# Two mixtures of experts on one core: the weighted sum of the two outputs moves into each mixture's own program

### Which function is being tuned?

```python
x = x + attention(layernorm(x))          # stage_attention
x = x + experts0(layernorm(x))           # mixture 0, Gelu, hidden 256, 8 experts, the best 2
x = x + graph_conv_and_lstm(layernorm(x))
x = x + experts1(layernorm(x))           # mixture 1, Relu, hidden 512, 8 experts, the best 2

# one mixture: for each row
w = softmax(top_k(x @ Wr + br, 2))       # w1, w2
out = w1 * expert_a(x) + w2 * expert_b(x)
```

### What does the change do?

`stage_fold` and `stage_combine` are gone; their loads, sums and stores stand as the last part of the experts' program, in the same block. SyncE, ScalarE and GpSimd wait for all sends (`all_sent_back`) where before only GpSimd did. The loads go into the memory of `made`, cut into eight buffers instead of four; the sums use the tiles `u`, the copied output the tile `back`, and PSUM two of the banks of `u`. One `recycle_semaphores` is left for the first mixture, after the sum, and none for the second. In the second mixture GpSimd's stores now follow its sends in one program.

```diff
+        NM, NT = 8, 4
+        def outputs(g):
+            at = g % NM * GT * 2 * P
+            return made[:, :, :].rearrange("p t n -> p (t n)")[:, at:at + GT * 2 * P].rearrange("p (k n) -> p k n", k=GT)
+        def all_sent_back(eng):
+            for i in range(NY):
+                eng.wait_ge(s[f"sent{i}"], len(range(i, SLOTS, NY)) * GT * 16)
         @block.sync
...
+            all_sent_back(sp)
+            for g in range(c.GROUPS):
+                if g >= NM:
+                    if affine:
+                        sp.wait_ge(s["both_in"], g - NM + 1)
+                    else:
+                        sp.wait_ge(s["first_in"], g - NM + 1)
+                        sp.wait_ge(s["second_in"], g - NM + 1)
+                sp.dma_start(outputs(g), pairs[:, g * GT:(g + 1) * GT, :]).then_inc(s[f"made_in{g % NM}"], 16)
         @block.gpsimd
...
-            for i in range(NY):
-                pool.wait_ge(s[f"sent{i}"], len(range(i, SLOTS, NY)) * GT * 16)
+            all_sent_back(pool)
+            if not affine:
+                for g in range(c.GROUPS):
+                    pool.wait_ge(s["out_ready"], g + 1)
+                    pool.dma_start(c.out[:, g * GN:(g + 1) * GN], back[:, g % NT, :]).then_inc(s[f"stored{g % NT}"], 16)
+                for i in range(NT):
+                    pool.wait_ge(s[f"stored{i}"], c.GROUPS // NT * 16)
         @block.tensor
...
+            if not affine:
+                pe.wait_ge(s["u_ready"], SLOTS * HC)
+                for g in range(c.GROUPS):
+                    turn_sums(g)            # the matmuls of stage_combine, into bank U_BANK + g % 2
         @block.scalar
...
+            if not affine:
+                act.wait_ge(s["ulo_ready"], SLOTS * HC)
+                all_sent_back(act)
+                for g in range(c.GROUPS + 1):
+                    if g < c.GROUPS:
+                        weigh_second(g)     # as in stage_combine
+                    if g:
+                        copy_out(g - 1)
         @block.vector
...
+            for g in range(c.GROUPS + 1):
+                if g < c.GROUPS:
+                    add_first(g)
+                if affine and g:
+                    dve.wait_ge(s["both_in"], g)
+                    group_stats(dve, c, g - 1)
+                if affine and g < c.GROUPS:
+                    add_second(g)
-def stage_fold(c, d, w1, w2):
...
-def stage_combine(c, d, w1, w2, out):
...
-def stage_mixture(c, d):
-        stage_experts(c, d, w1, w2)
-        recycle_semaphores(nc)
-        if d.layer == 0:
-            stage_fold(c, d, w1, w2)
-        else:
-            stage_combine(c, d, w1, w2, c.out)
-        recycle_semaphores(nc)
 def build(nc, ins, out):
...
             stage_mixture(c, c.scratch[0])
+            recycle_semaphores(nc)
             stage_row_stats(c, "norm2", False)
```

More of the change, by code:

```diff
@@ L1124, in fills, with stage_mixture @@
             yield self.rows[first:first + many, :].rearrange("(k p) n -> p k n", p=P), many // P
-def stage_experts(c, d, w1, w2):
+def stage_mixture(c, d):
     nc = c.nc
@@ L1182, in stage_experts @@
         passed, shift, place_f = (sb(n, [P, MOST]) for n in ("passed", "shift", "place_f"))
+        w1, w2 = sb("w1", [P, TILES]), sb("w2", [P, TILES])
         code_of = sb("code_of", [P, SLOTS])
@@ L1186, in stage_experts @@
         warm = sb("warm", [P, 1])
-        NX, NW, NY, UB = 4, 4, 8, 4
+        NX, NW, NY, UB, NM, NT = 4, 4, 8, 4, 8, 4
         rows = sbs("rows", [P, GT, ROW], n=NX)
@@ L1204, in stage_experts @@
                        "listed split_hi split_lo biases_out turned x_hi_ready x_lo_ready up u_ready uhi_ready ulo_ready down y_ready y_turned goal_ready to_ready back_ready raw_in0 raw_in1 table_out0 table_out1 "
-                       + " ".join(f"rows_in{i}" for i in range(NX)) + " " + " ".join(f"w_in{i}" for i in range(NW)))
-        s.update({n: nc.alloc_semaphore(f"{L}_{n}") for n in [f"went{i}" for i in range(len(PARTS))] + [f"sent{i}" for i in range(NY)]})
+                       + " ".join(f"rows_in{i}" for i in range(NX)) + " " + " ".join(f"w_in{i}" for i in range(NW))
+                       + " first_in second_in both_in out_ready " + " ".join(f"made_in{i}" for i in range(NM)))
+        s.update({n: nc.alloc_semaphore(f"{L}_{n}") for n in [f"went{i}" for i in range(len(PARTS))] + [f"sent{i}" for i in range(NY)]
+                  + [f"stored{i}" for i in range(NT)]})
         block = ctx.enter_context(nc.Block())
@@ L1224, in bias, with output @@
             return wt[j % NW][:, d.BIASES + at:d.BIASES + at + n].bitcast(F32)
+        pairs = d.made[0:2 * c.T, :].rearrange("(t p k) n -> p t (k n)", p=P, k=2)
+        def outputs(g):
+            at = g % NM * GT * 2 * P
+            return made[:, :, :].rearrange("p t n -> p (t n)")[:, at:at + GT * 2 * P].rearrange("p (k n) -> p k n", k=GT)
+        def output(g, k, which):
+            return outputs(g)[:, k, which * P:(which + 1) * P]
+        def all_sent_back(eng):
+            for i in range(NY):
+                eng.wait_ge(s[f"sent{i}"], len(range(i, SLOTS, NY)) * GT * 16)
         @block.sync
@@ L1415, in _, with turn_sums @@
                         turn_back(j - 2)
+            def turn_sums(g):
+                pe.wait_ge(s["first_in"], g + 1)
+                pe.wait_ge(s["second_in"], g + 1)
+                if g >= 2:
+                    pe.wait_ge(s["out_ready"], g - 1)
+                for k in range(GT):
+                    cs = slice(k * P, (k + 1) * P)
+                    pe.matmul(ps[:, U_BANK + g % 2, cs], u[g % 2][:, cs], c.ident[:, :], start=True, stop=False)
+                    m = pe.matmul(ps[:, U_BANK + g % 2, cs], u[2 + g % 2][:, cs], c.ident[:, :], start=False, stop=True)
+                m.then_inc(s["both_in"], 1)
+            if not affine:
+                pe.wait_ge(s["u_ready"], SLOTS * HC)
+                for g in range(c.GROUPS):
+                    turn_sums(g)
         @block.scalar
@@ L1480, in _, with weigh_second, copy_out @@
                     finish(j - 1)
+            def weigh_second(g):
+                act.wait_ge(s[f"made_in{g % NM}"], (g // NM + 1) * 16)
+                if g >= 2:
+                    act.wait_ge(s["both_in"], g - 1)
+                for k in range(GT):
+                    t = g * GT + k
+                    m = act.activation(u[2 + g % 2][:, k * P:(k + 1) * P], output(g, k, 1), ACT.Copy, scale=w2[:, t:t + 1])
+                m.then_inc(s["second_in"], 1)
+            def copy_out(g):
+                act.wait_ge(s["both_in"], g + 1)
+                if g >= NT:
+                    act.wait_ge(s[f"stored{g % NT}"], g // NT * 16)
+                act.copy(back[:, g % NT, :], ps[:, U_BANK + g % 2, :]).then_inc(s["out_ready"], 1)
+            if not affine:
[6 more added lines that the diff above has]
+                        copy_out(g - 1)
         @block.vector
@@ L1708, in _, with add_first @@
+            def add_first(g):
+                dve.wait_ge(s[f"made_in{g % NM}"], (g // NM + 1) * 16)
+                if not affine and g >= 2:
                     dve.wait_ge(s["both_in"], g - 1)
@@ L1710, in _ @@
                     t = g * GT + k
-                    m = dve.scalar_tensor_tensor(sums[g % 2][:, k * P:(k + 1) * P], made[g % NY][:, k, 0:P], w1[:, t:t + 1],
-                                                 c.x[:, t * P:(t + 1) * P], ALU.mult, ALU.add)
+                    xt = c.x[:, t * P:(t + 1) * P]
+                    to_sum = xt if affine else u[g % 2][:, k * P:(k + 1) * P]
+                    m = dve.scalar_tensor_tensor(to_sum, output(g, k, 0), w1[:, t:t + 1], xt, ALU.mult, ALU.add)
@@ L1713, in _, with add_second @@
                 m.then_inc(s["first_in"], 1)
[L1715 to L1720, removed]
+            def add_second(g):
+                dve.wait_ge(s["first_in"], g + 1)
                 for k in range(GT):
                     t = g * GT + k
[L1723 to L1748, removed]
-                m.then_inc(s["both_in"], 1)
@@ L1751, in _ @@
[L1751 to L1757, removed]
-def stage_mixture(c, d):
-    nc = c.nc
-    with ExitStack() as ctx:
-        w1, w2 = (ctx.enter_context(nc.sbuf_tensor(f"L{d.layer}mx_{n}", [P, c.TILES], F32)) for n in ("w1", "w2"))
-        stage_experts(c, d, w1, w2)
-        recycle_semaphores(nc)
-        if d.layer == 0:
-            stage_fold(c, d, w1, w2)
-        else:
-            stage_combine(c, d, w1, w2, c.out)
-        recycle_semaphores(nc)
+                    xt = c.x[:, t * P:(t + 1) * P]
@@ L1774, in build @@
+                    m = dve.scalar_tensor_tensor(xt, output(g, k, 1), w2[:, t:t + 1], xt, ALU.mult, ALU.add)
+                m.then_inc(s["both_in"], 1)
+            for g in range(c.GROUPS + 1):
[6 more added lines that the diff above has]
+                    add_second(g)
 def build(nc, ins, out):
```

### What does the profiler show before the change?

One profiled execution on the slowest core, in us unless ns is written; L12 is line 12 of the kernel. 1 busy time (PEld: TensorE's weight loads), 2 busy tenths in 40 slices (PEclk: granted clock), 3 DMA queues, 4 the chain that ended last, 5 costly groups with the idle time before them and its releaser, 6 DMA issues. The chain is left out here.

```text
span 1795.0 us, 24967 instructions
## 1 busy us (share of the span) xinstructions
PE 1290.3 (72%) x7424; PEld 1131.0 (63%) x7424; DVE 1147.1 (64%) x3071; ACT 878.3 (49%) x1455; POOL 814.9 (45%) x810
## 2 busy tenths in 40 slices
PE   2599995446656630279989769989955249999957
PEld 2499995334545520268878659888944238888847
DVE  6878885665646636753322497778776567777844
ACT  1388892115646620232222477666621117777736
POOL 1888881777777770000000010122004777777751
PEclk9899996558989975699999899999965559999988
DMA  5499500444646625211010499700003646887728
GB/s 192 109 273 268 132 1 28 136 128 156 193 147 191 192 86 157 67 35 35 24 48 23 119 273 270 167 1 1 1 26 121 214 172 209 259 258 257 250 94 281
DMA packets 243796, 250.96 MB, mean 140 GB/s; under 512 B 18400, under 2 KB 213728, under 8 KB 238048
## 3 DMA queue, kind: packets, MB, share of 16 engines
q1 hardware_dynamic: 224224, 207.59, 42.2%
q0 software_dynamic: 19456, 41.98, 6.6%
HBM read 125.18 MB, written 124.34 MB: 139 GB/s over the span
## 5 line engine op out<-in xcount | busy, mean ns | idle before, releaser
L987 POOL CAST ls_w_hi<-ls_raw 128x256 fp32r<-128x256 f32 (+1 forms) x10 | 6.1, 607 | 453.9 <-DMA ls_raw<-in_WhhT 335.0
L1316 POOL DMA_INDIRECT rows_out<-L1ex_back,L1ex_to x156 | 156.5, 1003 | 54.4 <-issue 46.7
L1316 POOL DMA_INDIRECT rows_out<-L0ex_back,L0ex_to x156 | 155.8, 999 | 47.6 <-issue 45.7
L404 POOL TENSOR_TENSOR att_e<-att_e,att_q 128x1024 f32<-128x1024 f32 x64 | 150.6, 2373 | 31.3 <-ACT att_e L462 31.3
L1309 POOL DMA_INDIRECT rows_in<-L1ex_made,L1ex_pos x128 | 129.2, 1009 | 57.1 <-issue 38.4
L1309 POOL DMA_INDIRECT rows_in<-L0ex_made,L0ex_pos x128 | 126.2, 986 | 58.1 <-issue 38.7
L1461 ACT ACTIVATE L1ex_u<-L1ex_ps,L1ex_wt 128x512 f32<-128x512 f32 x156 | 107.6, 690 | 57.9 <-PE L1ex_ps L1381 50.7
L1381 PE MATMUL L1ex_ps<-L1ex_x_hi,L1ex_wt 128*128 128x512 f32 x312 | 131.1, 421 | 4.1 <-DVE L1ex_x_lo L1597 3.7
L1087 PE MATMUL ls_ps<-gc_y_hi,ls_w_hi 128*128 128x344 f32 (+2 forms) x334 | 111.9, 335 | 28.2 <-ACT ls_go L1020 18.2
L1605 DVE TENSOR_TENSOR L1ex_u_lo<-L1ex_u,L1ex_u_hi 128x512 fp32r<-128x512 f32 x156 | 108.5, 695 | 36.0 <-ACT L1ex_u_hi L1463 30.8
L512 PE MATMUL att_ps<-att_Wh,att_pT 128*128 128x129 f32 x1024 | 126.4, 277 | 2.9 <-ACT att_pT L481 2.9
(11 more groups left out here) (341 smaller groups left out, 3936.6 us busy)
## 6 DMA issues: line engine op xcount, KB each, us to landing
rows_in<-unused_row SPq DMA_DIRECT2D x16, 4224.0 KB, 36.6
L1ex_wt<-split_weights SPq DMA_DIRECT2D x39, 1028.0 KB, 7.1
L0ex_wt<-split_weights SPq DMA_DIRECT2D x39, 516.0 KB, 4.5
L0ex_rows<-rows_in SPq DMA_DIRECT2D x39, 264.0 KB, 2.9
L1ex_rows<-rows_in SPq DMA_DIRECT2D x39, 264.0 KB, 3.4
fo_made<-rows_out SPq DMA_DIRECT2D x16, 512.0 KB, 3.9
gc_adj<-in_adjT SPq DMA_DIRECT2D x16, 512.0 KB, 3.7
split_weights<-L1ex_wt SPq DMA_DIRECT2D x8, 1024.0 KB, 8.0
```

What stands on the lines that cost most here:

```text
L404: pool.tensor_tensor(e[i % NE][:, :], e[i % NE][:, :], q[i % NQ][:, :], ALU.add).then_inc(s["e_ready"], 1)
L987: pool.tensor_copy(w_hi[w][:, cols], raw[w][:, cols]).then_inc(s["next_hi"], 1)
L1316: pool.indirect_dma_start(d.made[:, :], bass.IndirectOffsetOnAxis(to[j % NY][:, k:k + 1], 0), back[:, j % NY, k * P:(k + 1) * P], None).th ...
```

### How long did it take before?

| what | value |
|---|---|
| time, median of 3 (lowest to highest) | 1800.74 us (1799.27 to 1801.95) |
| the profiled execution: its time / its span | 1796.75 us / 1795.0 us |
| busy over the span: PE, DVE, ACT, POOL | 72%, 64%, 49%, 45% |
| first sum: first load issued, first and last use of a load by DVE | 685.67, 689.68 and 734.7 us |
| first sum, 690 to 740 us: DVE busy, DMA | 47.86 of 50 us, 149 GB/s |
| second sum: first load issued, first TensorE work, last output store issued | 1749.23, 1754.76 and 1790.10 us |
| second sum: 2 groups on PE at full clock | 1763.08 to 1767.00 us, 1.96 us a group |
| second sum: issue to landing, min/median/max, of loads and stores together | 4.1/5.3/7.1 us; stores and the rest of that tile 2.3/4.7/6.4 us |
| second sum: PEclk 1740 to 1750, 1750 to 1795 us | 0.50, 0.88 |
| last barrier of the kernel: drains and semaphores of recycle_semaphores | 1794.3 to 1794.9 us |

### Faster or slower?

The edit hardly moved the run time (-0.47%).

The changed kernel takes 1792.60 us in the median of 6 runs (1787.69 to 1793.55); the kernel before took 1800.66 us in 6 runs (1799.27 to 1801.95). The ratio is 0.9953, with a 95% interval of 0.9943 to 0.9963: 8.1 us less. The profiled execution took 1792.28 us, its span is 1790.5 us.

The account below looks back on a forecast made before the run. Nothing computes where the change acts; VectorE limits the first sum, TensorE with ScalarE the second. 5.6 + 5.6 + 0.6 + 0.3 - 1.7 - 1.6 = 8.8 us off 1800.7 gives 1791.9 us, between 1788 and 1796.5.

Parts of the forecast that it names:

- The gaps: Between the last landed sends and the first load, in each mixture: SyncE loads at once, winning about 5.6 us each.
- The clears come back behind the first sum: First mixture, behind the sum: semaphore clears moved there, some 17 on PE at 1.9 us, cost 1.7 us.
- The clears and the barrier at the kernel's end go away: End of the kernel: the semaphore clears and their barrier disappear, winning 0.6 us.
- Eight buffers: Loads of both sums: eight load buffers give little, 0.3 us, since engines limit the sums.
- the drain at the kernel's end: Second mixture, very end: GpSimd's drain costs 3.3 us if a fixed price, else nearly nothing; entered at half, 1.6 us.
- The way to the other side: Second sum: eight loads in flight starve output stores, about 10.5 us, ending near 1804 us; slower by over 0.2% got 0.03.

### Why was the prediction right, and where one term was not?

**The cause.** The gain comes from 5.7 us of waiting that went away in each of the two mixtures, between the landing of the last indirect send and the first load of the outputs. In each gap, 3.3 us were GpSimd's DRAIN, the instruction at the end of the program block, and 1.9 us the semaphore clears with their barrier; the other 0.5 us are the hand-over between blocks. Two runs show the parts: with the drain alone put back ahead of the loads in the changed kernel, the loads stood 3.5 us behind the sends again and the kernel took 1795.6 us against 1792.6, although its last drain was 3.3 us shorter; with the clears alone taken from the gap in the kernel before, the gap was 3.8 us instead of 5.7 and the time 1797.4 us against 1799.7.

**The gaps: forecast 5.6 us each, measured 5.7.** SyncE's first load now starts 0.1 us behind its last wait for the sends (678.6 to 678.7, and 1742.4 to 1742.5). Right in place and size.

**The clears come back behind the first sum: forecast 1.7 us, measured 1.9.** VectorE waits 2.65 us for the next stage instead of 0.75. Of the 5.7 us that the first mixture won it so keeps 3.8. The forecast counted the engine with the slowest clears, PE, and that was right: PE took 1.9 us for its 17.

**The clears and the barrier at the kernel's end go away: forecast 0.6 us, measured 0.7.** Before, 0.7 us lay between the end of the last block (1794.2) and the last semaphore (1794.9); now the kernel ends with the block.

**Eight buffers: forecast 0.3 us, measured nothing that can be told from scatter.** From the first load to the last store, the second sum took 40.6 us with eight and 40.9 us with four; with four buffers alone the changed kernel took 1792.3 us against 1792.6. The reason given was that the sums are bound by their engines and not by the loads. The times fit it, but don't prove it for the second sum: with eight buffers that stretch took 39.3 us in an execution in which TensorE's clock rose early (2.9 us behind its first matmul), and with four it took 40.9 us in one in which it rose nearly as early (3.6 us). With four buffers the loads may have held it up by about 1 us; no run settles it.

**The term that missed: the drain at the kernel's end, entered at half, 1.6 us, measured 3.3.** The prediction left open whether it is "a fixed price of having sent indirectly" or a wait for something long finished. In size it is the first, in full. The drain took 3.33 us behind 284 indirect sends, 1.36 us behind 16 output stores, and 4.63 us behind all of them, 45 us after the last send was issued. It goes with the DMAs that GpSimd issued since its last drain, and not with the block: with one drain put early, where GpSimd idled, the last one fell to 1.36 us and the kernel took 1789.4 us instead of 1792.6. With the stores issued by SyncE, so that GpSimd's drain ran beside the sum, the kernel ended 0.4 us after SyncE's last wait and took 1788.0 us, against 1792.6. The prediction also overlooked that a drain of 1.36 us already stood behind the stores of the kernel before; it costs the same in both and so didn't enter the difference.

**The sum.** With the terms as the two traces have them it is 5.7 + 5.7 + 0.3 + 0.7 - 1.9 - 3.3 = 7.2 us, close to the 7.3 us by which the touched stretches differ there. The measured medians differ by 8.1 us, with 6.7 to 10.3 us as the interval (the ratios of 0.9963 and 0.9943, times 1800.66). The missing 0.9 us is within that interval and has no cause that was shown; stretches with no changed instruction differed by 2 us between executions. So the forecast of 8.8 us came close partly by luck: a term too favourable by 1.7 us met medians that lie 0.9 us further apart than the sum of the traces.

**The way to the other side did not come.** Eight loads of 512 KB in flight were feared to starve the output stores: were a store to land after 9.9 us instead of 4.7, the kernel would have ended near 1804 us. The loads' median from issue to landing rose from 5.3 us (the figure that the table of the kernel before gives for loads and stores together, though it is of the loads alone) to 9.1 us. The stores' median rose only from 4.7 to 5.5 us, and the longest from 6.4 to 7.0 us, below the 7.8 us in which four buffers turn at 1.96 us a group; ScalarE waited for a store once, 0.5 us. The Trainium skill, in DMA: Bandwidth & Descriptors, section SWDGE vs HWDGE vs iDMA, says that the DMAs of GpSimd and those of SyncE feed different queues inside each DMA engine, which takes them in turn. The traces agree with the separate queues. The first store of GpSimd was issued at 1753.19 with five loads of SyncE in flight, and landed at 1759.02, ahead of the last two of them (1759.26 and 1761.35). With the stores issued by SyncE too, the first one, at 1751.67, again had five loads in flight, and landed at 1758.40, behind all five (the last at 1757.74). There the fear came true in part: a store took up to 8.6 us, more than the 7.8, and ScalarE waited for stores seven times, 3.2 us in all.

### What carries over to other kernels?

Look at what lies between the last landing of one stage and the first issue of the next: here 5.7 us of drain, clears and barrier, seen only in the sequencers' rows, since no engine was busy. Where GpSimd has sent many DMAs, let another engine wait for them and go on, and take the drain while GpSimd idles or let another engine issue the last stores, so that it doesn't stand at the end. Bookkeeping that is moved rather than dropped comes back where it lands: of its 5.7 us, the first mixture kept 3.8.

### What did the runs show of the hardware?

- A drain of GpSimd took microseconds although all its DMAs had landed. Right behind the landing of 284 indirect sends it took 3.32 to 3.34 us in every trace, and 1.36 us behind 16 stores of 256 KB. It is no constant per DMA: that is 12 ns for a send, 85 ns for a store. Whether it goes by the number of DMAs, their size or only their kind was not tried.
- The two parts add within 2%: 3.33 + 1.36 = 4.69 us, measured 4.63, with the sends landed 43 us before. The drains of GpSimd in the blocks of semaphore clears, with no DMA issued since the drain before, took 34 to 41 ns.
- PE's 13 semaphore clears took 1.4 us and 17 took 1.9 us, though each is shown with 56 ns: they start about 0.12 us apart.
- The Trainium skill states in the same section of DMA: Bandwidth & Descriptors that direct and indirect DMAs of GpSimd alike have their descriptors made in software. The queues agree: with the 16 output stores moved to SyncE, the software queue moved 37.79 MB instead of 41.98, less by those 4.19 MB.
